# Experts in pairs with two result buffers, first product in pairs of chunks, second product by chunk

**Profile.** One profiled execution on the slowest core, in us unless ns is written; L12 is line 12 of the kernel. 1 busy time (PEld: TensorE's weight loads), 2 busy tenths in 40 slices (PEclk: granted clock), 3 DMA queues, 4 the chain that ended last, 5 costly groups with the idle time before them and its releaser, 6 DMA issues.

```text
span 1153.3 us, 16258 instructions
## 1 busy us (share of the span) xinstructions
PE 1066.4 (92%) x5370; PEld 889.2 (77%) x5370; DVE 721.4 (63%) x1007; ACT 529.3 (46%) x1012; POOL 642.7 (56%) x595
## 2 busy tenths in 40 slices
PE   7998999999999999999999889889888998988886
PEld 5886877888878888878888768777777777777775
DVE  5568585485884685883776874655555555555552
ACT  3334343343453343443343435555555555555552
POOL 0153453725553733564563666577777777666676
PEclk9999999999999999999999989899999999999998
DMA  7500015001224000331005116977777777878762
GB/s 284 192 1 1 28 36 183 19 1 46 110 77 152 10 10 37 128 146 37 1 28 174 55 64 176 290 201 202 215 208 212 206 207 206 211 212 223 207 165 38
DMA packets 140263, 144.14 MB, mean 125 GB/s; under 512 B 71720, under 2 KB 106536, under 8 KB 138168
## 3 DMA queue, kind: packets, MB, share of 16 engines
q1 hardware_dynamic: 129816, 116.22, 32.6%
q0 software_dynamic: 10400, 27.31, 9.1%
HBM read 108.86 MB, written 34.65 MB: 124 GB/s over the span
## 4 chain that ended last, share of the span: by engine, by line
PE 42%; DVE 16%; POOL 13%; issue 12%; DMA 11%; ACT 3%; POOLq 1%; SPq 0%; DVEq 0%; ACTq 0%
PE ps L1146 13%; PE ps L1148 13%; PE ps L1147 13%; DMA out<-ry,id_row 10%; POOL hsq L1119 5%; POOL h_lo L1122 4%; DVE ps L777 4%; POOL out L1107 3%; DVE xr L797 2%; DVE xr L799 2%; DVE pT_lo L651 2%; DVE prob_t L828 2%; DVE neg_max L823 2%; DVE x L763 1%; ACT h_hi L608 1%
## 5 line engine op out<-in xcount | busy, mean ns | idle before, releaser
L651 DVE TENSOR_TENSOR wu_lo<-w_raw,wu_hi 128x1024 fp32r<-128x1024 f32 x128 | 168.4, 1344 | 77.1 <-ACT wu_hi L461 77.1
L1146 PE MATMUL ps<-wu_hi,h_hi 128*128 128x512 f32 x256 | 110.5, 432 | 47.3 <-DVE wu_lo L651 31.6
L1146 PE MATMUL ps<-xe_hi,wu_hi 128*128 128x256 f32 x512 | 145.5, 284 | 0.9 <-ACT relu L606 0.6
L1147 PE MATMUL ps<-xe_lo,wu_hi 128*128 128x256 f32 x512 | 144.9, 283 | 0.0
L1148 PE MATMUL ps<-xe_hi,wu_lo 128*128 128x256 f32 x512 | 144.8, 283 | 0.0
L1122 POOL TENSOR_TENSOR h_lo<-hsq,h_hi 128x256 fp32r<-128x256 f32 x128 | 126.5, 992 | 16.3 <-DVE hsq L928 7.5
L461 ACT ACTIVATE wu_hi<-w_raw 128x1024 fp32r<-128x1024 f32 x128 | 129.6, 1046 | 0.0
L606 ACT ACTIVATE relu<-ps 128x256 f32<-128x256 f32 x128 | 48.2, 376 | 176.3 <-PE ps L1148 114.6
L530 ACT ACTIVATE prob<-ps,neg_max 128x1024 f32<-128x1024 f32 x32 | 35.7, 1117 | 198.4 <-DVE neg_max L823 198.4
L1119 POOL TENSOR_TENSOR hsq<-relu 128x256 f32<-128x256 f32 x112 | 112.3, 1002 | 12.6 <-ACT relu L606 8.9
L777 DVE COPY ps<-prob_t 32x256 f32<-32x256 f32 (+1 forms) x288 | 114.9, 399 | 5.0
(11 more groups left out here) (185 smaller groups left out, 2485.9 us busy)
## 6 DMA issues: line engine op xcount, KB each, us to landing
w_raw<-in_L_cond_w_key SPq DMA_DIRECT2D x64, 512.0 KB, 8.0
w_raw<-in_L_cond_w_value SPq DMA_DIRECT2D x64, 512.0 KB, 3.5
g_row<-gate_slots SPq DMA_DIRECT2D x16, 514.0 KB, 4.0
x_in<-in_x SPq DMA_DIRECT2D x8, 1024.0 KB, 5.8
x<-in_x SPq DMA_DIRECT2D x4, 2048.0 KB, 9.0
out<-x SPq DMA_DIRECT2D x4, 2048.0 KB, 8.9
xrow<-xk_slots SPq DMA_DIRECT2D x64, 128.0 KB, 4.1
wv_raw<-in_L_cond_Wv SPq DMA_DIRECT2D x2, 1024.0 KB, 11.6
```

Of the source, the lines that this page charges most:

```text
L651: tt(out, in_, hi_part.bitcast(F32), ALU.subtract).then_inc(done, 1)
L1146: nc.tensor.matmul(out, l_hi, r_hi, start=start, stop=False)
L1147: nc.tensor.matmul(out, l_hi, r_lo, start=False, stop=False)
```

**Timings so far.**

| | before |
|---|---|
| time, median of 3 runs | 1155.53 us (1153.81 to 1155.55) |
| profiled execution: its own time | 1154.99 us |
| profiled execution: span | 1153.3 us |
| mean granted TensorE clock | 0.974 |
| busy: PE / DVE / ACT / POOL | 1066.4 / 721.4 / 529.3 / 642.7 us |
| chain that ended last: PE / DVE / POOL / issue / DMA | 42 / 16 / 13 / 12 / 11% |
| h_lo on POOL, 128x256, 128 times | 126.5 us, 992 ns each |
| hsq on POOL, 128x256, 112 times | 112.3 us, 1002 ns each |
| wu_lo on DVE, 128x1024, 128 times | 168.4 us, 1344 ns each |

**Task.**

```python
# layer 0 (X1 is one row per batch, X2 = x)
Q2, K2 = X2 @ Wq2 + bq2, X2 @ Wk2 + bk2
V = concat(X1e, X2) @ Wv + bv
A = softmax(Q2 @ K2.T / sqrt(D)) - alpha * softmax(Q1 @ K1.T / sqrt(D))
x = x + A @ V
# layer 1
dxprev = xprev - x                       # xprev: x shifted by one token
xk, xr = x + dxprev * time_maa_k, x + dxprev * time_maa_r
e_idx = token_ids * 5099 % E
pos = rank of the token within its expert; keep = pos < C
expert_in = xk scattered to (E, C, D)
h = square(relu(einsum('ecd,edf->ecf', expert_in, w_key)))
expert_out = einsum('ecf,efd->ecd', h, w_value)
y = expert_out gathered back (0 for dropped tokens)
r = sigmoid(xr @ w_recept.T)
x = x + r * y
```

**Patch.**

- The first product writes two chunks side by side into a whole PSUM bank (128x512), one signal per pair; relu, square and remainder are then made per pair. VectorE makes every square, as max(ps, 0) times relu in one instruction, followed by one value unit; GpSimd keeps the remainders.
- The second product runs chunk by chunk, both halves of the slots in turn; the last expert keeps the old order.
- ry lies in the space of x1 and has two buffers, as has id_row; experts run in pairs, and ids wait for the adds of two experts before.
- Rows of an expert are fetched one expert earlier, between key and value units; the second expert's rows before the wait for the gates.
- Three gate rows (L, L+1, L+2, where L = 25) are made by GpSimd instead of two, and moves of the last block are reordered.

```diff
-        POOL_GATES = (L + 1, L + 2)
+        POOL_GATES = (L, L + 1, L + 2)
@@ sync
             load_rows(0)
+            sp.wait_ge(r_blocks, 1)
+            load_rows(1)
             for k, q in enumerate(g_stored): ...
             load_gates(0)
-            def expert_loads(e, first):
-                sp.wait_ge(r_blocks, e + 1)
-                load_rows(e + 1)
+            def next_loads(e, last):
                 for u in range(UNITS):
-                    if u == KU and not first:
-                        next_gates(e)
+                    if u == KU and not last:
+                        sp.wait_ge(r_blocks, e + 2)
+                        load_rows(e + 2)
                     wait_lo(sp, e, u)
                     load_unit(e + 1, u)
+                sp.wait_ge(ids_ok, e + 1)
+                sp.wait_ge(r_ok, e + 1)
+                load_gates(e + 1)
@@ scalar
             def hidden(e, first):
-                for f in range(FC):
-                    act.wait_ge(h_done, FC * e + f + 1)
...
+                for g in range(KU):
+                    act.wait_ge(h_done, KU * e + g + 1)
+                    if not first or g >= 2:
+                        act.wait_ge(hsq_ok, KU * e + g - 1)
+                    nc.scalar.activation(relu[:, g % 2, :], ps[:, 2 + g, :], ACT.Relu).then_inc(relu_ok, 1)
+                    act.wait_ge(relu_ok, KU * e + g + 1)
+                    hi(h_hi[:, 2 * g:2 * g + 2, :]..., relu[:, g % 2, :], h_hi_ok, func=ACT.Square)
+                    unit_split(e, KU + g, first)
@@ vector
-            def second_units(e): ...
+            def hidden(e, first):
+                for g in range(KU):
+                    dve.wait_ge(relu_ok, KU * e + g + 1)
+                    if not first or g >= 2:
+                        dve.wait_ge(h_lo_ok, KU * e + g - 1)
+                    stt(hsq[:, g % 2, :], ps[:, 2 + g, :], 0.0, relu[:, g % 2, :], ALU.max, ALU.mult
+                        ).then_inc(hsq_ok, 1)
+                    unit_split(e, KU + g)
-            def expert(e, last):
-                second_units(e - 1)
+            def expert(e, par, last):
                 rows_split(e)
                 for u in range(KU):
                     unit_split(e, u)
                 if not last:
                     row_blocks(e + 1)
-                weigh(e - 1)
+                weigh(e - 1, 1 - par)
+                hidden(e, False)
@@ gpsimd
+            def hidden(e):
+                for g in range(KU):
+                    pool.wait_ge(h_hi_ok, KU * e + g + 1)
+                    pool.wait_ge(hsq_ok, KU * e + g + 1)
+                    tt(h_lo[:, 2 * g:2 * g + 2, :]..., hsq[:, g % 2, :], h_hi[:, 2 * g:2 * g + 2, :]..., ALU.subtract
+                       ).then_inc(h_lo_ok, 1)
-            def take_ids(e):
+            def take_ids(e, par):
                 pool.wait_ge(ld_grow, 16 * (e + 1))
-                    for q in added:
-                        pool.wait_ge(q, 16 * e)
+                if not isinstance(e, int) or e >= 2:
+                    pool.wait_ge(added[par], 16 * (e - par))
@@ tensor
             def hidden(e, first):
...
+                for g in range(KU):
+                    wait_lo(pe, e, g)
+                    if not first:
+                        pe.wait_ge(hsq_ok, KU * (e - 1) + g + 1)
...
+            def out_ready(e, f):
+                if f % 2 == 0:
+                    pe.wait_ge(h_lo_ok, KU * e + f // 2 + 1)
+                    wait_lo(pe, e, KU + f // 2)
             def expert_out(e):
-                for t in range(CT):
-                    for f in range(FC):
...
+                for f in range(FC):
+                    out_ready(e, f)
+                    for t in range(CT):
+                        op = out_step(f, t)
...
```

More of the change, by code:

```diff
@@ L34, in build @@
     KU = UNITS // 2
-    DVE_SQUARE = 5
     LATE = 2
@@ L68, in build @@
         id_keep = sb("id_keep", [P, NT, 2], I32)
-        id_row = sb("id_row", [P, CT, 2], I32)
+        id_row = sb("id_row", [P, 2, CT, 2], I32)
         dx = sb("dx", [P, D], F32)
@@ L84, in build @@
         wrT_lo = sb("wrT_lo", [P, DC, D], F32R)
-        with ExitStack() as room:
-            ry = alloc(room)("ry", [P, CT, D], F32)
         xk = sb("xk", [P, 2, D], F32)
@@ L166, in build @@
             sbs = alloc(room)
-            relu = sbs("relu", [P, 2, CAP], F32)
-            hsq = sbs("hsq", [P, 2, CAP], F32)
+            relu = sbs("relu", [P, 2, 2 * CAP], F32)
+            hsq = sbs("hsq", [P, 2, 2 * CAP], F32)
         xr = sb("xr", [P, 2, D], F32)
@@ L234, in build @@
         y_done, ry_ok, r_ok = sem("y_done"), sem("ry_ok"), sem("r_ok")
-        added = [sem(f"added{i}") for i in range(CT)]
+        added = [sem(f"added{i}") for i in range(2)]
         settled = sem("settled")
@@ L243, in build @@
         xk_last = sem("xk_last")
-        hsq_dve = sem("hsq_dve")
         TR0, OUT0, HI0 = 8, 5, 4
@@ L281, in build @@
         L = NT - LAG
-        POOL_GATES = (L + 1, L + 2)
+        POOL_GATES = (L, L + 1, L + 2)
         def xr_row(n):
-            return x_in[:, 2 + n % 2, :] if n in POOL_GATES else xr[:, n % 2, :]
+            return x_in[:, (0, 2, 3)[n - L], :] if n in POOL_GATES else xr[:, n % 2, :]
         def by_dve(n):
@@ L332, in build, with ry @@
         r_row = x1[:, 0:CT, :]
+        def ry(par):
+            return x1[:, CT * (1 + par):CT * (2 + par), :]
         def x1_of(b):
@@ L434, in _ @@
             load_gates(0)
-            def expert_loads(e, first):
-                sp.wait_ge(r_blocks, e + 1)
-                load_rows(e + 1)
+            def next_loads(e, last):
                 for u in range(UNITS):
-                    if u == KU and not first:
-                        next_gates(e)
+                    if u == KU and not last:
+                        sp.wait_ge(r_blocks, e + 2)
+                        load_rows(e + 2)
                     wait_lo(sp, e, u)
                     load_unit(e + 1, u)
[L445 to L453, removed]
+                sp.wait_ge(ids_ok, e + 1)
+                sp.wait_ge(r_ok, e + 1)
+                load_gates(e + 1)
+            next_loads(0, False)
+            with sp.Fori(1, E - 2) as e:
+                next_loads(e, False)
+            next_loads(E - 2, True)
             for q in added:
-                sp.wait_ge(q, 16 * E)
+                sp.wait_ge(q, 16 * CT * E // 2)
         @block.scalar
@@ L555, in batch @@
                             p_move(j, 0)
+                        if s == NT - 1:
+                            for j in range(J):
+                                p_move(j, 1)
                         act.wait_ge(out_done, PV(b, i - 1) + 1)
@@ L559, in batch @@
                         p_hi_part(0)
-                        for j in range(J):
-                            p_move(j, 1)
+                        if s < NT - 1:
+                            for j in range(J):
+                                p_move(j, 1)
                     act.wait_ge(p_act, s + 1)
@@ L581, in unit_split @@
                 elif u < KU:
-                    act.wait_ge(h_done, FC * (e - 1) + 2 * u + 2)
+                    act.wait_ge(h_done, KU * (e - 1) + u + 1)
                 elif u < UNITS - 1:
@@ L601, in hidden @@
             def hidden(e, first):
-                for f in range(FC):
-                    act.wait_ge(h_done, FC * e + f + 1)
[L604 to L610, removed]
+                for g in range(KU):
[4 more added lines that the diff above has]
+                    act.wait_ge(relu_ok, KU * e + g + 1)
+                    hi(h_hi[:, 2 * g:2 * g + 2, :].rearrange("p f n -> p (f n)"), relu[:, g % 2, :], h_hi_ok,
+                       func=ACT.Square)
+                    unit_split(e, KU + g, first)
             gate_out(L)
@@ L793, in shifted_rows @@
                 if n >= 2:
-                    dve.wait_ge(g_t_done, n - 1)
+                    dve.wait_ge(g_t_done, max(m for m in range(n) if (n - m) % 2 == 0 and m not in POOL_GATES) + 1)
                 before = x_before[:] if j == 0 else tile(b, j - 1)
@@ L840, in batch @@
                     if s == NT - 1:
+                        for j in range(J):
+                            p_move(j, 1)
                         gate_split(L)
+                        shifted_rows(L + 3)
                     if i:
@@ L845, in batch @@
                         p_lo_part(b, i, g)
-                        if i == J - 1 and g == 0:
+                        if i == J - 1 and g == 0 and s < NT - 1:
                             for j in range(J):
@@ L859, in batch @@
                         gate_split(s + 1 - LAG)
-                    if s + 2 >= LAG and s < NT - 1:
+                    if s + 2 >= LAG and s < NT - 2:
                         shifted_rows(s + 2 - LAG)
@@ L879, in rows_split, with weigh @@
                    ).then_inc(t_lo, 1)
-            def weigh(e):
+            def weigh(e, par):
                 for t in range(CT):
@@ L886, in weigh @@
```

(115 more changed lines are left out.)

**Estimate beforehand.** TensorE, with gaps, was taken to bound the expert stage. Taking off 36 us of waits, about 10 of slow clock and about 9 at gates and entry, together 55 us, gave 1155.5 - 55 = 1100 us, range 1080 to 1132 us.

**Effect.** The kernel now needs 7.0% less time.

The changed kernel takes 1074.24 us (median of 4 runs, 1073.93 to 1075.03) against 1155.42 us for the kernel before in the same runs: a ratio of 0.9304, 95% interval 0.9286 to 0.9321, or 81 us less.

What follows compares the result with a forecast made beforehand.

Steps and rivals of the forecast that it cites:

- the order by chunk: In the expert stage: the second product starts with the first chunk's remainder instead of running through all first; no separate size.
- the closed round: GpSimd's chunks take 15 us an expert, then 6.9 us idle until the previous expert's adds land, before it takes the ids.
- both waits of TensorE: From 740 us on: 27 us for VectorE's wu_lo and 16 us for GpSimd's h_lo, some 44 us.
- VectorE's added squares: Four squarings of 128x512 per expert, 0.7 us each, 2.8 us on about 14 us, staying under TensorE's 22 to 23 us.
- Transfers: In the expert stage: busy share would rise from 0.77 to about 0.88 with a shorter period.
- the sum: 36 us of waits, about 10 from the clock, about 9 from gates and entry: together 55 us off 1155.5 us.
- the slow clock: Mean granted clock of 0.96 loses some 16 us over the expert stage; fewer gaps give back about 10.
- the gates and the entry to the experts: Gates between 650 and 700 us (9.3 us idle) and entry, with second expert's rows fetched earlier, give about 9 us.
- Taking the squares off GpSimd: In the expert stage: named beside the second buffer as part of removing TensorE's waits; no separate size.

**Why it came out faster than predicted.**

**The cause.** The kernel before ran its experts at the length of a closed round through GpSimd: squares and remainders (16 us), issue of the adds (2.7 us), landing of the adds and taking of the next ids (8.4 us), 27.2 us from one expert's ids to the next, while TensorE has 22.4 us of matmuls for an expert. The change opens the round, by a second buffer for the weighed results and the ids, and lets TensorE want the remainders later, by the order of the second product, so the experts run at 22.4 us. Fifteen periods of 4.8 to 5 us less are 72 to 75 us. TensorE's own times agree: first matmul of the experts to last, 707.95 to 1142.5 us before, 705.57 to 1065.5 us after, 434.6 against 359.9 us, 74.7 us less. Another 2.4 us come from the experts' earlier start and 4 us from a shorter end, together the 81 us between the spans.

**The parts overlap.** Two result buffers alone, put into the kernel before, gave 46 us (1106.3 us). Adding the second product by chunk gave another 24 (1082.5 us), with all squares but one still on GpSimd. The remaining 8 us are the other parts together, and they lie around the entry to the experts: behind the gates that kernel still had a wait of 4.1 us at the first expert, which the changed kernel has not, and its experts began 2.8 us later. No run took these parts apart, and none had the order by chunk without the second buffer. From the other side, the changed kernel lost 8 us when the ids waited for the adds of the expert just before, as with one buffer (1082.5 us, one run), 14.5 us with the old order of the second product (1088.8 us), and 1 us with the squares back on GpSimd (1075.4 us).

**What the prediction had right.** It named the closed round (GpSimd's chunks, then idle until the adds have landed, and VectorE held up by the ids) as the root of both waits of TensorE, and that the order by chunk lets the second product begin with the first remainders. VectorE's added squares did stay hidden: 680 ns each where 0.7 us was said, VectorE 80% busy from 800 to 1060 us. Transfers rose to 0.92 of the time, 0.88 was said, and one window stood at 1.00 without a wait of TensorE for a load.

**What failed: the sum, which valued TensorE's gaps too low.** The prediction named one root for all the waits and yet took only 36 of 44 us of them off. It put the slow clock at 16 us and gave back 10. And it priced a wait at the idle time that the profile shows, with nothing for what a wait costs beside that. The runs showed this in its place, for the 74.7 us by which TensorE's expert stage shrank:

- All the waits went: 43 us from 740 us on, 47 us with one of 4.2 us at the first expert. The others in the stage came to 1 us, and 0.8 us of waits is left after.
- All the slow clock went. The granted clock was 0.96 over the stage before, 4% of 435 us or 17 us, and 1.00 after. The reading of 16 us was right, the 10 was not.
- Some 40 waits cost about 0.3 us each on top of their length, by estimate 11 us. This term was at nothing.

The three make 75 us. The last term is seen where the granted clock was 1.00 (1002 to 1142 us of the kernel before, timeline of PE):

```profile
1055.29 0.39 PE L1147 MATMUL ps<-wu_lo,h_hi 128*128 128x512 f32 x1
1055.52 0.40 PE L1148 MATMUL ps<-wu_hi,h_lo 128*128 128x512 f32 x1
1057.20 0.50 PE L1146 MATMUL ps<-wu_hi,h_hi 128*128 128x512 f32 x1 [1.28 <-POOL h_lo L1122]
1057.53 0.39 PE L1147 MATMUL ps<-wu_lo,h_hi 128*128 128x512 f32 x1
```

Matmuls follow each other 0.23 us apart. At the wait the next one starts 1.68 us after the last, 1.45 us late, and the one behind it after 0.33 us, another 0.10 us late: 1.55 us lost at a wait listed with 1.28. The profile draws each matmul 0.39 us long, so that an idle time begins 0.16 us late. The changed kernel with the old order of the second product shows the same price: 15 waits of 10.1 us in all, at a clock of 1.00, cost 14.5 us.

The clock term is seen after the 4.2 us wait at the first expert of the kernel before:

```profile
723.91 0.79 PE L1146 MATMUL ps<-wu_hi,h_hi 128*128 128x512 f32 x1 [4.22 <-DVE wu_lo L651]
...
726.63 0.63 PE L1146 MATMUL ps<-wu_hi,h_hi 128*128 128x512 f32 x1
727.06 0.63 PE L1147 MATMUL ps<-wu_lo,h_hi 128*128 128x512 f32 x1
...
729.22 0.39 PE L1147 MATMUL ps<-wu_lo,h_hi 128*128 128x512 f32 x1
729.45 0.39 PE L1148 MATMUL ps<-wu_hi,h_lo 128*128 128x512 f32 x1
```

Matmuls start 0.43 us apart (1.2 GHz) until about 728.5 us and 0.23 us apart (2.4 GHz) behind that: the wait cost 4.2 us and then some 2 us more. In the kernel after, the clock stands at 1.00 from 700 to 1060 us. The Trainium skill ("TensorE: Matmul & The Clock Gate", section "HAM oscillation — how this bites in real kernels") describes a loop whose waits between groups of matmuls bring the clock down each time, so that the matmuls behind are slow too. The trace agrees at this wait, but not at every one: between 1002 and 1142 us TensorE waited 15 times, 17.4 us in all, and the granted clock was 1.00.

A sum by periods instead of waits would have been closer: 15 times 27.2 less the 22 to 23 us that the prediction itself gave TensorE is 63 to 78 us, waits, clock and all in one.

**Smaller misses: the gates, the entry and the end.** The prediction counted on 9 us from the gates and the entry to the experts. TensorE idled 9.3 us between 650 and 700 us before and 10.2 us after: the waits there did not go, they moved (before to gate rows made by GpSimd and VectorE, x_in and xr, after to VectorE's remainders for the gates and the attention, xrT_lo and pT_lo). No run tells whether the third gate row on GpSimd or the reordered moves did that. What was gained is the 2.4 us of the earlier start, and the 4.2 us wait at the first expert, which is counted above. The end, 4 us shorter, was not in the sum.

**What its own weighing got wrong.** Taking the squares off GpSimd was named beside the buffer as a remedy. By itself, with one buffer, it gave 17 us (1135.3 us, one run): its trace shows VectorE waiting 4.3 and 4.6 us for the next expert's rows in two turns that follow each other. With the other parts in place it gave about 1 us.

**What to carry to other kernels.**

Before summing an engine's waits, read the period of the loop off one marker (here the ids, 27.2 us apart) and set it beside the busiest engine's work in a period (22.4 us): the difference, times the turns, was the gain here (74.7 us, where TensorE's listed waits came to 47), since it holds the slow clock and the full price of each wait. The closed round that fills the period is the thing to cut. A round that goes through the landing of a transfer is cut either by a second buffer or by less work in it, and the two do not add: the buffer was worth 46 us in the old kernel and 8 in the new (one run). The order of the consumer counts as much as the speed of the producer: by chunk instead of by half was worth 24 us with slow remainders and 14.5 with fast ones.

**What the runs showed of the hardware.**

GpSimd's square of 128x256 took 0.61 us at 905.03 and 1.60 us at 906.41, where VectorE was in a subtraction with both operands in SBUF (906.23 to 907.55 us); its mean of 1.0 us is a mixture. VectorE's line:

```profile
906.23 1.32 DVE L651 TENSOR_TENSOR wu_lo<-w_raw,wu_hi 128x1024 fp32r<-128x1024 f32 x1
```

The Trainium skill ("SBUF — State Buffer", section "Who interferes with whom") says that such a VectorE instruction contends with a GpSimd instruction that reads SBUF and that the later one is held until the first is done; the trace agrees, with 1.0 us added to a square that began 1.1 us before the subtraction's end.

The ids' copy of 128x4 took 0.19 us before and 1.36 us in the mean after, where it runs beside the adds that GpSimd has just issued; it cost nothing there. From the start of an expert's second add to the ids that waited for its landing the kernel before took 7.8 to 9.4 us in the loop, with the DMA engines 0.77 busy, and 5.3 and 5.4 us for the last two experts that waited, with the DMA engines 0.40 busy from 1100 us on.
